# Six of 32 gate products an image moved to GpSimd, and TensorE's loop turned

**Profiler page.** The page is one execution under the profiler, slowest core; times in us unless marked ns, Lnnn a source line. Parts: engine busy times, 40 slices in busy tenths (PEclk is TensorE's granted clock), DMA queues, the critical chain, the costliest instruction groups (busy, mean ns, idle before and its releaser), DMA issues.

```text
span 2748.7 us, 55718 instructions
## 1 busy us (share of the span) xinstructions
PE 1909.1 (69%) x18900; PEld 1266.6 (46%) x18900; DVE 2614.1 (95%) x1887; ACT 2016.3 (73%) x2495; POOL 2186.1 (80%) x1207
## 2 busy tenths in 40 slices
PE   4665466456645777778777787777767777777774
PEld 4665466456645544434444444433434444444431
DVE  7999999999998999999999999999999999999997
ACT  5788778878877577777777777777777777777774
POOL 8999999999997576776767767677676776767767
PEclk8788778778876677766767667676776667766665
DMA  9999989989991089898988999898898998988985
GB/s 336 410 373 333 317 301 330 331 305 312 333 322 44 16 302 302 298 304 304 307 297 298 306 304 309 289 303 296 306 303 296 306 302 299 314 292 298 307 284 213
DMA packets 250052, 811.11 MB, mean 295 GB/s; under 512 B 47866, under 2 KB 53284, under 8 KB 249892
## 3 DMA queue, kind: packets, MB, share of 16 engines
q1 hardware_dynamic: 246488, 802.33, 84.4%
q10 hardware_dynamic: 3404, 6.30, 0.6%
HBM read 532.19 MB, written 276.34 MB: 294 GB/s over the span
## 4 chain that ended last, share of the span: by engine, by line
POOL 44%; issue 29%; DVE 13%; PE 9%; ACT 2%; POOLq 1%; DMA 1%; DVEq 0%; ACTq 0%; SPq 0%
POOL image L468 23%; POOL scaled L428 15%; DVE scaled L794 5%; PE conv_ps L899 4%; POOL cmax_b L432 3%; DVE cmax_b L777 3%; DVE wmax L767 2%; PE csum_ps L890 1%; DVE normed L712 1%; PE gates_ps L1007 1%; PE turn_ps L828 1%; DVE gates_ps L692 1%; POOL z_h L444 1%; PE csum_ps L828 1%; POOL gate_ws L459 1%
## 5 line engine op out<-in xcount | busy, mean ns | idle before, releaser
L468 POOL TENSOR_TENSOR image<-image,scaled 128x1024 f32<-128x1024 f32 x499 | 1177.4, 2362 | 453.4 <-DVE scaled L794 453.2
L613 ACT ACTIVATE scaled<-image,small 128x1024 f32<-128x1024 f32 x502 | 622.4, 1240 | 378.9 <-POOL image L468 378.6
L794 DVE TENSOR_TENSOR scaled<-gates_ps,scaled 128x1024 f32<-128x1024 f32 x502 | 603.3, 1202 | 76.6 <-PE gates_ps L828 36.9
L559 ACT ACTIVATE normed<-image,small 128x1024 f32<-128x1024 f32 x512 | 628.9, 1231 | 25.9 <-DVE cmax_b L777 15.3
L518 ACT ACTIVATE normed<-image,small 128x1024 f32<-128x1024 f32 x512 | 589.2, 1151 | 77.5 <-issue 16.6
L428 POOL TENSOR_TENSOR scaled<-image 128x1024 f32<-128x1024 f32 x256 | 604.2, 2371 | 8.1 <-DVE wmax L705 4.3
L692 DVE SCALAR_TENSOR_TENSOR gates_ps<-image,small,gates_ps 128x1024 f32<-128x1024 f32 x480 | 592.8, 1280 | 0.0
L777 DVE TRANSPOSE_TENSOR_REDUCE cmax_b<-normed 128x64 f32<-128x2048 f32 x256 | 588.8, 2300 | 0.0
L767 DVE TENSOR_REDUCE wmax<-normed 128x16 f32<-128x2048 f32 x256 | 580.1, 2266 | 5.4 <-ACT normed L559 5.3
L890 PE MATMUL csum_ps<-normed,mean_strip 128*32 128x128 f32 x8192 | 445.3, 353 | 125.4 <-ACT normed L559 100.7
L1007 PE MATMUL gates_ps<-pix,gw_stack 54*128 54x512 bf16 (+2 forms) x1024 | 429.4, 505 | 119.0 <-DVE scaled L794 91.5
(11 more groups left out here) (100 smaller groups left out, 1315.2 us busy)
## 6 DMA issues: line engine op xcount, KB each, us to landing
image<-in_x SPq DMA_DIRECT2D x256, 1024.0 KB, 7.5
out<-image SPq DMA_DIRECT2D x512, 512.0 KB, 4.2
image<-in_x SPq DMA_DIRECT2D x480, 512.0 KB, 5.0
kept_pools<-pools ACTq DMA_DIRECT2D x16, 384.0 KB, 2.3
pools<-kept_pools SPq DMA_DIRECT2D x16, 384.0 KB, 4.6
pix<-via_s SPq DMA_DIRECT2D x240, 12.0 KB
bands<-via_lines SPq DMA_DIRECT2D x1, 2688.0 KB, 12.8
via_s<-ws_parts SPq DMA_DIRECT2D x64, 24.0 KB, 4.0
```

What stands on the lines that cost most here:

```text
L468: pool.tensor_tensor(image[:, r, f, :], image[:, r, f, :], scaled_unit(s, last), ALU.add).then_inc(added, 1)
L559: act.activation(normed[:, k % 2, f, :], image[:, k, f, :], ACT.Identity, scale=col(A, f), bias=col(D, f)).then_inc(normed_ready, 1)
L613: act.activation(scaled_unit(s, last), image[:, r, f, :], ACT.Identity, scale=col(A3, f), bias=col(D3, f)).then_inc(scaled_ready, 1)
L794: dve.tensor_tensor(unit_px, gates_ps[:, f, :], unit_px, ALU.mult).then_inc(gated, 1)
```

**Timings so far.**

| what | before |
|---|---|
| median of 3 runs | 2752.09 us (2750.1 to 2753.71) |
| the profiled execution's own time | 2750.43 us |
| its span in the profile | 2748.7 us |
| VectorE busy | 2614.1 us, 95% |
| GpSimd busy | 2186.1 us, 80% |
| ScalarE busy | 2016.3 us, 73% |
| TensorE busy (matmul) | 1909.1 us, 69% |
| DMA, whole span | 811.11 MB, 295 GB/s |

**Task.**

```python
x_norm = (x - mean) * jax.lax.rsqrt(var + EPS) * bn_w + bn_b          # mean, var over images, rows, columns
gate(z, w, b) = sigmoid(conv7x7(stack([z.max(axis=1), z.mean(axis=1)]), w) + b)
o1 = x_norm * gate over (channels, columns)     # pooled along the rows, "h"
o2 = x_norm * gate over (rows, channels)        # pooled along the columns, "w"
o3 = x_norm * gate over (rows, columns)         # pooled along the channels, "s"
out = x + gamma * (o1 + o2 + o3) / 3.0
```

**Change tried.** Of the 32 units of every image but the last, six (1, 4, 16, 19, 22 and 25) are multiplied by GpSimd instead of VectorE. ScalarE copies the gates of such a unit from PSUM to a new buffer `gates_sb`, GpSimd multiplies that buffer by the scaled unit in place, and then adds it to the image; the copy waits until the sum of the last such unit is done, and the scaled place is free once the product is made. The buffer `pools` goes, its part being taken by a stretch of `normed` in the first sweep and by the places of the convolution inputs in the second, where three loads bring the kept pools straight in. The tables of the gate chain move: the sigmoids by one unit, the copies into `gw_stack` into three units of their own, the loads of the s gate for the lower half by one. TensorE writes the transposed h gate into `gates_ps` first, and only then waits for the stacks and the rows of pixels; its loop over the images runs from unit 11 of one image to unit 10 of the next.

```diff
-    SPLIT_AT, SIGMOID, PICK_AT, STACK = after_turn(3), after_turn(4), after_turn(4), after_turn(6)
-    LEAVE_S, FIRST_S = after_turn(5), {t + 6 + part: part for t, part in TURN.items()}
+    SPLIT_AT, SIGMOID, PICK_AT = after_turn(3), after_turn(5), after_turn(4)
+    STACK, STACK_OLD, STACK_NEW = after_turn(6), after_turn(7), after_turn(8)
+    LEAVE_S, FIRST_S = after_turn(4), {t + (7 if part == LOW else 5): part for t, part in TURN.items()}
+    PE_BACK = 11
...
-    POOLS = range(10, 13)
-    H_CONV = {13 + n: range(2 * n, 2 * n + 2) for n in range(TAPS)}
+    POOLS_BACK, POOLS = min(S_MAX) + 1, range(11, 14)
+    H_CONV = {14 + n: range(2 * TAPS * n // 6, 2 * TAPS * (n + 1) // 6) for n in range(6)}
...
+    ON_POOL = (1, 4, 16, 19, 22, 25)
...
-        pools = sb("pools", [P, 3, C])
+        gates_sb = sb("gates_sb", [P, TPX])
...
             def add_x(j, s, last=False):
                 r, f = divmod(s, 2)
-                pool.wait_ge(gated, unit(j, r, f) + 1)
-                pool.tensor_tensor(image[:, r, f, :], image[:, r, f, :], scaled_unit(s, last), ALU.add
-                                   ).then_inc(added, 1)
+                if on_pool(s, last):
+                    pool.wait_ge(gates_out, pool_units(j, s) + 1)
+                    pool.wait_ge(scaled_ready, unit(j, r, f) + 1)
+                    pool.tensor_tensor(gates_sb[:, :], gates_sb[:, :], scaled[:, f, :], ALU.mult
+                                       ).then_inc(pool_gated, 1)
+                    pool.wait_ge(pool_gated, pool_units(j, s) + 1)
+                else:
+                    pool.wait_ge(gated, dve_units(j, s, last) + 1)
+                product = gates_sb[:, :] if on_pool(s, last) else scaled_unit(s, last)
+                pool.tensor_tensor(image[:, r, f, :], image[:, r, f, :], product, ALU.add).then_inc(added, 1)
...
+            def gates_to_sbuf(j, s, first=False):
+
+                act.wait_ge(gates_ready, unit(j, s // 2, s % 2) + 1)
+                if not (first and s == ON_POOL[0]):
+                    i = ON_POOL.index(s)
+                    act.wait_ge(added, unit(j, 0, ON_POOL[i - 1]) + 1 if i else unit(j - 1, 0, ON_POOL[-1]) + 1)
+                act.activation(gates_sb[:, :], gates_ps[:, s % 2, :], ACT.Identity).then_inc(gates_out, 1)
...
                     if not fill:
                         scale(j, s // HALVES, s % HALVES, first, last)
+                        if on_pool(s, last):
+                            gates_to_sbuf(j, s, first)
...
-                    if not fill:
+                    if not fill and not on_pool(s, last):
                         gate_unit(j, s // HALVES, s % HALVES, last)
...
-            def spread(j, r, f, first=False):
+            def spread(j, r, f, first=False, last=False):
 
                 g = r // GTILES
-                if r == 0 and f == 0:
-                    pe.wait_ge(h_sigmoid, j + 1)
+                if not (first and r == 0):
+                    i, before = (j, 2 * r + f - 2) if r else (j - 1, UNITS + f - 2)
+                    if on_pool(before, last and r):
+                        pe.wait_ge(gates_out, pool_units(i, before) + 1)
+                    else:
+                        pe.wait_ge(gated, dve_units(i, before, last and r) + 1)
+                if r == 0:
+                    if f == 0:
+                        pe.wait_ge(h_sigmoid, j + 1)
+                    for row in range(ROWS):
+                        turn(gates_ps[:, f, row * W:(row + 1) * W], gate_h[:, f * P:(f + 1) * P],
+                             start=row % QROWS == 0, stop=False)
...
-            steps(-1, fill=True)
-            steps(0, first=True)
-            with pe.Fori(1, N - 1) as j:
-                steps(j)
+            steps(-1, fill=True, begin=FILL)
+            steps(0, first=True, end=PE_BACK)
+            with pe.Fori(0, N - 2) as j:
+                steps(j, begin=PE_BACK)
+                steps(j + 1, end=PE_BACK)
+            steps(N - 2, begin=PE_BACK)
             steps(N - 1, last=True)
```

More of the change, by code:

```diff
@@ L78, in triple_gate_kernel @@
     assert all(s >= 4 * g - 4 for s, g in S_ROWS.items() if g)
-    POOLS = range(10, 13)
-    H_CONV = {13 + n: range(2 * n, 2 * n + 2) for n in range(TAPS)}
+    POOLS_BACK, POOLS = min(S_MAX) + 1, range(11, 14)
+    H_CONV = {14 + n: range(2 * TAPS * n // 6, 2 * TAPS * (n + 1) // 6) for n in range(6)}
     H_SIGMOID = max(H_CONV) + 1
     FILL = UNITS - LEAD
-    assert max(SIGMOID) < UNITS - 3 and min(POOLS) > min(S_MAX) and min(EARLY) > max(SIGMOID) - UNITS
+    ON_POOL = (1, 4, 16, 19, 22, 25)
+    assert max(STACK_NEW) < UNITS and PE_BACK > max(step for step, part in PICK_AT.items() if part == LOW) and min(POOLS) > min(S_MAX) and min(EARLY) > max(SIGMOID) - UNITS
     TAIL = 12
@@ L135, in triple_gate_kernel @@
         wsum = wmax
+        pools = normed[:, 1, 1, 0:3 * C].rearrange("p (a c) -> p a c", c=C)
+        z_pools = (z_h[:, 1, PAD:PAD + C], z_h[:, 0, PAD:PAD + C], z_w[:, 1, PAD:PAD + C])
         squares = a_row[:, :, :].rearrange("p a (u t f) -> p (a u) t f", t=TILES, f=HALVES)
@@ L211, in triple_gate_kernel @@
         gated = sem("gated")
+        gates_out = sem("gates_out")
+        pool_gated = sem("pool_gated")
         added = sem("added")
@@ L241, in dve_adds, with on_pool, pool_units, dve_units @@
             return sum(d < s for d in DVE_ADDS)
+        def on_pool(s, last):
+            return s in ON_POOL and not last
+        def pool_units(j, s, last=False):
+            return j * len(ON_POOL) + (0 if last else sum(p < s for p in ON_POOL))
+        def dve_units(j, s, last=False):
+            return j * (UNITS - len(ON_POOL)) + s - (0 if last else sum(p < s for p in ON_POOL))
         def gate_image(j, part):
@@ L288, in _, with pools_back @@
                     sp.dma_start(image[:, k], x_t[n, k]).then_inc(loaded[k], 16)
+            def pools_back(n):
+                for a, z in enumerate(z_pools):
+                    sp.dma_start(z, kept[n][:, a]).then_inc(pools_in, 16)
             sp.wait_ge(pools_kept, 16 * N)
-            sp.dma_start(pools[:, :, :], kept[N - 1]).then_inc(pools_in, 16)
-            sp.wait_ge(consts, CONSTS)
+            sp.wait_ge(consts, IDENTS)
+            pools_back(N - 1)
             def leave_gate_s(m, part):
@@ L315, in step @@
             def step(j, here, after, first=False, last=False):
-                if not last:
-                    sp.wait_ge(z_scaled, (j + 1) * 3)
-                    sp.dma_start(pools[:, :, :], kept[after]).then_inc(pools_in, 16)
                 for s in range(UNITS):
+                    if s == POOLS_BACK and not last:
+                        sp.wait_ge(ws_conv, half_count(j, LOW) + 1)
+                        pools_back(after)
                     if s in S_ROWS and not (last and S_ROWS[s] == 0):
@@ L442, in normalise_pool @@
                 d_all = a_row[:, 2:4, :].rearrange("p a q -> p (a q)")
-                z = (z_h[:, 1, PAD:PAD + C], z_h[:, 0, PAD:PAD + C], z_w[:, 1, PAD:PAD + C])[n]
-                pool.tensor_tensor(z, pools[:, n, :], (a_row_w[:, :], a_all, a_row_w[:, :])[n], ALU.mult
+                z = z_pools[n]
+                pool.tensor_tensor(z, z, (a_row_w[:, :], a_all, a_row_w[:, :])[n], ALU.mult
                                    ).then_inc(z_scaled, 1)
@@ L476, in steps @@
                         if s == POOLS[0]:
-                            pool.wait_ge(pools_in, 16 * (j + 2))
-                            pool.wait_ge(ws_conv, half_count(j, LOW) + 1)
+                            pool.wait_ge(pools_in, 3 * 16 * (j + 2))
                         normalise_pool(j + 1, s - POOLS[0])
@@ L484, in _ @@
             pool.wait_ge(rows_out, 2)
-            pool.wait_ge(pools_in, 16)
+            pool.wait_ge(pools_in, 3 * 16)
             for n in range(3):
@@ L549, in _, with normalise @@
             act.wait_ge(stat, STAT_STEPS)
-            def normalise(m, k, f, first=False):
+            def normalise(m, k, f, first=False, fill=False):
                 if not first:
                     act.wait_ge(reloaded[k * HALVES + f], 16 * m)
+                if fill and (k, f) == (1, 1):
+                    act.wait_ge(pools_kept, 16 * N)
                 if f == 0 and not (first and k < 2):
@@ L588, in stack_new, with stack_old @@
                                bias=col(ONES)[0:OLD]).then_inc(w_stacked, 1)
-            def stack_rest(m, part):
+            def stack_old(part):
                 g = part * PICKS
@@ L597, in stack_rest @@
                                ).then_inc(w_stacked, 1)
-                stack_new(part, slice(2, PICKS))
             def scale(j, r, f, first=False, last=False):
@@ L610, in scale @@
                     act.wait_ge(dve_added, dve_adds(before) + 1)
+                elif not (first and before < 0) and on_pool(before % UNITS, last and before >= 0):
+                    i, b = (j, before) if before >= 0 else (j - 1, before + UNITS)
+                    act.wait_ge(pool_gated, pool_units(i, b) + 1)
```

(23 more changed lines are left out.)

**Effect.** Slower: a run takes 0.79% more time than it did.

| what | before | after |
|---|---|---|
| median, 4 runs each | 2751.1 us (2748.47 to 2753.71) | 2770.35 us (2768.51 to 2772.78) |
| ratio to before, 95% interval | | 1.0079 [1.0066, 1.0093] |
| the profiled execution's own time, its span | 2750.43, 2748.7 us | 2768.51, 2766.8 us |
| VectorE busy | 2614.1 us | 2515.3 us |
| GpSimd busy | 2186.1 us | 2394.4 us |

The kernel became 0.8% slower. VectorE, which sets the pace, has 99 us less to do, and the kernel is 18 us longer in the profile. The work went as planned, and more waiting came in than work went out.

What follows compares the result with a forecast made beforehand. VectorE was taken to set the second sweep's pace at 113.6 us an image; 9 us saved less 2 to 3 us given back leaves 107 us, 6.2 us on 15 images, so 2659 us, range 2620 to 2715 us.

Steps and rivals of the forecast that it cites:

- the products: Second sweep: six products of 1.2 us or a little less leave VectorE, about 7 us an image.
- the copies: ScalarE gets six copies of about 1.2 us, 7 us on 83 us, staying under VectorE's 102 us.
- the h gate: Writing it into PSUM before the other waits should save some 2 us of the 2.8 us an image waited there.
- 2 to 3 us an image given back: Part of the 9 us gain lost to GpSimd coming close, TensorE busy over three quarters, and late loads.
- the case made for a slower kernel: Two-place scaled and gate buffers make engines wait in turn, 1.5 us lost per unit; about 2775 us; slower by over 0.2%: 0.06.
- 97 us were forecast: GpSimd gets six products of 2.36 us, 14 us on 82 to 84 us, staying under VectorE's 102 us.
- a saving of 6.2 us on 15 images: Second sweep at 107 us an image: 93 us saved in all, giving 2659 us; first sweep and last image unchanged.

**Why the prediction was wrong.**

**The outcome and its main cause.** 2659 us was forecast, 2770.35 us measured, 0.8% slower than before. The main cause is a second stop of TensorE at the jump of its turned loop. In the profile of the changed kernel TensorE stands still twice at unit 11 of an image, 2.5 to 3.9 us and 3.5 to 5.9 us, where the kernel before had one stop of 1.4 to 2.4 us, and VectorE waits 6.6 us an image for the gates (3.2 us before, nearly all of it for the transposed h gate, which the change does away with). With only the loop's head put at another place of an instruction block, by an alignment ahead of the loop, the second stop went and the kernel took 2698.1 us, 72 us less and 1.8% faster than before. With only the loop put back it took 2716.87 us, and with only the jump moved to unit 30 it took 2699.26 us.

**The step that failed.** The sum put the turned loop at nothing, without a reason: it counted the products, the copies, the h gate and 2 to 3 us an image given back for engines and queues near their limit. What it left was about 5 us of waits an image for VectorE; measured were 13.0 us. The jump was neither in the sum nor in the case made for a slower kernel, though the trace of before had TensorE idle for "issue" (for nothing that the profile shows) in front of the first work of a round, 18.3 us in 10 images. That stop stood between two images; the change moved it to unit 11 and, by the place of the loop's head, made it two stops one after the other. The count of instruction packets points to a second block fetched at each jump: 157 in each of the three kernels with that loop as it was, 144 in all others, 13 more for 13 jumps. The Trainium skill, "Runtime: NRT & Kernel Launch", section "Instruction fetch mechanics", says that instructions come in blocks of 16 KiB, and that a taken branch whose target is not at hand has to wait for the target's block by DMA. The traces agree: 2.36 MB in 144 packets is 16 KB each, and the stops stand at the jump.

**The term that was too small.** 2 to 3 us an image were given back for GpSimd and ScalarE being close to full, for TensorE and for late loads together. The wait for the normalised unit alone was 5.2 us. GpSimd was busy 95.9 us an image where 97 us were forecast, and ScalarE 88.3 us where 90 us were, but the order of ScalarE's stream puts the copy and a scaling that waits for GpSimd ahead of the unit that VectorE needs next, and VectorE comes for it 1.1 us earlier because it skipped its product. With six odd units in place of a mix of odd and even ones, the same work on every engine, the kernel took 2719.07 us and this wait was 0.8 us an image.

**What held.** VectorE's work fell by 6.4 us an image, where about 7 us were forecast. The wait for the transposed h gate, 29.9 us in 10.6 images, went altogether, more than the 2 us an image forecast. Product and sum on GpSimd took 2.36 and 2.38 us. With no product on GpSimd and the loop as changed the kernel took 2769.35 us, so beside this loop the six products neither lost nor gained: their 6.4 us went nearly all to the wait for the normalised unit (5.2 us).

**Two sums that do not come out, and luck.** The forecast took 107 us an image and a saving of 6.2 us on 15 images; 113.6 us less 6.2 us is 107.4 us, and with 107 us the saving is 6.6 us and the time 2653 us, which changes nothing. The case made for a slower kernel was that the scaled and gate buffers, with two places each, make the engines wait for each other in turn, 1.5 us for each of six units over what is saved. That would be 9 us an image and some 2887 us, and its "about 2775 us" is 1.5 us an image in all. That this figure lies near the measured 2770.35 us is luck: VectorE's waits for the scaled unit fell from 16.5 to 12.6 us in 1200 us, GpSimd waited 4.9 us for the copies, and without any product moved the time was the same. Of that case one piece did occur: ScalarE, waiting 1.98 us for a place that GpSimd's sum frees, delays the normalised unit.

**Where the expected gain was.** With the alignment and the odd units together the kernel took 2668.82 us, near the forecast of 2659 us, and VectorE's waits were 5.1 us an image, about what the forecast had left. So the two costs, the second stop and the wait for the normalised unit, hold nearly all of the miss. They do not add up exactly (101.5 us together, 72 and 51 us apart). The DMA shares were 0.94 and 0.95, and later loads may be a part of the rest; that is not shown.

**What stays open.** What the six products are worth with the head aligned was not measured, as no kernel was run with the alignment and without them; nor was the reordered gate chain run by itself. A single stop, of 1.0 to 4.2 us where it is seen, remained in the kernels with 144 packets; whether the gates of the next unit could be queued ahead of it was not tried. The place of the head in its block was not read in the kernel as changed; that a block ends just behind it is concluded from the one record between the stops, from the 13 packets and from the run with the alignment. In the kernel with the loop put back VectorE waited longer for the scaled unit than in the changed kernel (29.3 us against 12.6 us), and why was not followed up.

**What to carry to other kernels.**

Moving the edge of a long loop moves a stop of its engine, and can make it longer: look in the trace for idle time with no releaser in front of the loop's first work, count the instruction packets, and where there is one more for each jump, try an alignment of the loop's head. With one stop only, units 11 and 30 were equally good edges here (2698.1 and 2699.26 us); the edge at unit 0 took 2716.87 us, for a reason that stays open. When work is taken from the engine that sets the pace, ask what it does next in the time that it gained, and whether the engine that now has more to do stands in the way of just that: the same six products were worth 51 us more at odd units than at mixed ones. The busy share of the helping engine does not show this (ScalarE was busy 92 of 120 us); the order of its stream does.

**What the runs showed of the hardware that was not expected.**

- The place of a loop's head within a block of instructions was worth 72 us in 2770 (2770.35 to 2698.1 us), with the same work in the same order.
- From 1000 to 2600 us one such jump cost TensorE one stop of 1.0 to 4.2 us, where one is seen, in the kernels with 144 instruction packets, and two stops of 5.1 to 10.6 us together in those with 157.
- ScalarE copied 128x1024 floats from PSUM to SBUF in 1.01 us, while its scaling of the same size from SBUF took 1.24 us.
